# A graph network's first layer norm: order of statistics, low parts and one-hots, and the number of identity matmuls

## The edit

After the gates' transpose TensorE does 6 identity matmuls instead of 24. VectorE takes both tiles' layer norm statistics before it reads the gates' transposed maximum, and makes its weighted one-hots of group 0 after its low parts of XT and mix_v. ScalarE makes the squared one-hots ahead of the gates' exponential, rounds one quarter of mix_v before the high part of XT instead of two, and leaves its weighted one-hots until all of mix_v is rounded. GpSimd makes one source one-hot instead of two ahead of the powers, and the other three after mix_v's low parts.

```diff
@@ TensorE
             transpose(take("gateT")[:, 0:P], gmax[:, 0:1].broadcast_to([P, P]), ident[:, :])\
                 .then_inc(full_of("gateT"), 1)
-            keep_warm(24)
+            keep_warm(6)
             to_features("xT0", XN, LN_IN0)
@@ VectorE
             dve.wait_ge(dst_ready, 1)
+            for t in range(NT):
+                dve.wait_ge(x_loaded[t], 16)
+                ln_stats(LN_IN0, t, X)
             filled(dve, "gateT")
             v.tensor_reduce(gmax[:, 1:2], bank("gateT")[:, 0:P], AX.X, ALU.max).then_inc(read_of("gateT"), 1)
             stored(dve, "gateT")
             v.tensor_scalar(gmax[:, 2:3], gmax[:, 1:2], 0.0, -1.0, ALU.max, ALU.mult).then_inc(gate_neg, 1)
-            for t in range(NT):
-                dve.wait_ge(x_loaded[t], 16)
-                ln_stats(LN_IN0, t, X)
             for t in range(NT):
                 ln_apply(LN_IN0, t, X, XN)
...
-            weighted_hots(0, range(2))
             for t in range(NT):
                 turned_low("xT0", XT, t)
             weight_low("mix_v")
+            weighted_hots(0, range(2))
@@ ScalarE
-            act.wait_ge(gate_neg, 1)
-            s.activation(ew[:, 1, :], ew[:, 0, :], ACT.Exp, bias=gmax[:, 2:3]).then_inc(gate_exp, 1)
             act.wait_ge(consts, IOTA_CONST)
             act.wait_ge(dst_ready, 1)
             squared_hots(0, 1)
-            for c in range(2):
+            act.wait_ge(gate_neg, 1)
+            s.activation(ew[:, 1, :], ew[:, 0, :], ACT.Exp, bias=gmax[:, 2:3]).then_inc(gate_exp, 1)
+            round_quarter(quarter("mix_v", 0))
+            turned_high("xT0", XT)
+            for c in range(1, 4):
                 round_quarter(quarter("mix_v", c))
             weighted_hots(0, range(2, EG))
-            turned_high("xT0", XT)
-            for c in range(2, 4):
-                round_quarter(quarter("mix_v", c))
             weight_high("mix_k")
@@ GpSimd
             pool.wait_ge(dst_ready, 1)
-            source_hots(0, range(2))
+            source_hots(0, range(1))
             rsqrt(LN_IN0)
-            source_hots(0, range(2, EG))
             weight_low("mix_v")
+            source_hots(0, range(1, EG))
             weight_low("mix_k")
```

## The computation

```python
edge_index = jnp.stack([src, dst])
edge_index_t = jnp.stack([src, dst], axis=1)
xn = _layernorm(x, axis=-1)                 # (x - mean) / sqrt(var + eps), 256 x 512
x = x + _L0_gnn_ref(xn, edge_index, L0_gnn_weight, L0_gnn_bias) \
      + _L0_mix_ref(xn[None], L0_mix_Wq, L0_mix_bq, L0_mix_Wk, L0_mix_bk, L0_mix_Wv, L0_mix_bv, L0_mix_Wp, L0_mix_bp)[0]
...
# second graph network, on the edge weights (weighting_gate):
m = jnp.maximum(jnp.max(weighting_gate), jnp.float32(0.0))
exp_e = jnp.exp(weighting_gate - m)
row_sum = jax.ops.segment_sum(exp_e, src, num_segments=n_nodes)
```

## Baseline

| | |
|---|---|
| Median of 3 runs | 366.95 us (364.99 to 367.45) |
| Profiled execution | 363.99 us |
| Its span in the profile | 362.2 us |
| TensorE matmul (PE) busy | 343.3 us, 95% |
| VectorE (DVE) busy | 232.1 us, 64% |
| ScalarE (ACT) busy | 193.9 us, 54% |
| GpSimd (POOL) busy | 196.1 us, 54% |
| Chain that ended last | PE 83%, DVE 9%, ACT 2%, issue 2%, DMA 1%, POOL 1% |

### Its profile

How to read it: one execution, slowest core, us unless ns; L and a number is a source line. 1 busy time by engine, 2 the same in 40 slices (tenths; PEclk the granted TensorE clock), 3 DMA queues, 4 the chain that set the end, 5 groups by cost and what they waited for, 6 DMA issues and landing times.

```text
span 362.2 us, 6820 instructions
## 1 busy us (share of the span) xinstructions
PE 343.3 (95%) x2429; PEld 306.5 (85%) x2429; DVE 232.1 (64%) x436; ACT 193.9 (54%) x456; POOL 196.1 (54%) x172
## 2 busy tenths in 40 slices
PE   8999999999999899989878999989999999799996
PEld 8889898679888699978767699969999898799884
DVE  3999987734485612488898881355448757879700
ACT  4999548637993222273066991258156752457300
POOL 4899266125897330116136997069056970659910
PEclk9999999989999999999999999999999999899999
DMA  7970240029967250000039966145223660312000
GB/s 241 339 243 1 49 134 2 0 66 294 381 204 171 51 118 0 2 0 2 0 107 307 345 194 197 48 148 162 71 67 116 200 213 20 111 49 76 1 29 29
DMA packets 24403, 43.33 MB, mean 120 GB/s; under 512 B 3634, under 2 KB 3634, under 8 KB 24370
## 3 DMA queue, kind: packets, MB, share of 16 engines
q1 hardware_dynamic: 24082, 42.85, 37.9%
q10 hardware_dynamic: 288, 0.05, 0.1%
HBM read 42.37 MB, written 0.52 MB: 118 GB/s over the span
## 4 chain that ended last, share of the span: by engine, by line
PE 83%; DVE 9%; ACT 2%; issue 2%; DMA 1%; POOL 1%; SPq 1%; POOLq 0%; DVEq 0%
PE bank L542 15%; PE bank L529 10%; PE bank L549 7%; PE bank L533 5%; PE bank L824 4%; PE bank L836 4%; PE bank L514 4%; PE bank L838 3%; PE bank L803 3%; PE bank L692 3%; PE bank L520 2%; PE bank L519 2%; PE bank L518 2%; PE bank L715 2%; PE bank L609 2%
## 5 line engine op out<-in xcount | busy, mean ns | idle before, releaser
L1936 POOL TENSOR_TENSOR wl<-wraw,wh 128x512 fp32r<-128x512 f32 x123 | 166.0, 1350 | 71.1 <-ACT wh L1644 62.4
L1644 ACT CAST wh<-wraw 128x512 fp32r<-128x512 f32 (+1 forms) x136 | 78.3, 626 | 16.0 <-PE bank L533 5.2
L542 PE MATMUL bank<-XT,wh 128*128 128x256 f32 x208 | 52.2, 289 | 1.2 <-POOL wl L1936 1.2
L542 PE MATMUL bank<-XT,wl 128*128 128x256 f32 x208 | 51.3, 284 | 0.0
L542 PEld LDWEIGHTS bank<-XT,wh 128*128 128x128 f32 x208 | 40.2, 193 | 1.7 <-issue 1.0
L542 PEld LDWEIGHTS bank<-XT,wl 128*128 128x128 f32 x208 | 40.2, 193 | 0.0
L1926 POOL TENSOR_TENSOR rstd<-ve,half 128x1 f32<-128x1 f32 x14 | 8.5, 608 | 52.8 <-DVE ve L1101 52.7
L1720 ACT ACTIVATE PR<-bank,nmax 128x256 f32<-128x256 f32 (+1 forms) x64 | 29.4, 475 | 3.1 <-DVE nmax L1260 2.8
L1267 DVE COPY PT<-bank 128x512 f32<-128x512 f32 (+1 forms) x32 | 20.2, 650 | 16.3 <-PE bank L824 16.3
L549 PE MATMUL bank<-XT,wh 128*128 128x256 f32 x208 | 28.8, 283 | 0.0
L549 PEld LDWEIGHTS bank<-XT,wh 128*128 128x128 f32 x208 | 26.6, 191 | 0.0
(11 more groups left out here) (295 smaller groups left out, 784.3 us busy)
## 6 DMA issues: line engine op xcount, KB each, us to landing
wraw<-in_weights SPq DMA_DIRECT2D x88, 256.0 KB, 3.6
wraw<-in_sp_w SPq DMA_DIRECT2D x22, 256.0 KB, 4.5
wraw<-in_ffn_w SPq DMA_DIRECT2D x20, 256.0 KB, 5.8
wraw<-in_tm_w SPq DMA_DIRECT2D x16, 256.0 KB, 6.5
rslot<-in_rows SPq DMA_DIRECT2D x9, 256.0 KB, 6.7
X<-in_x SPq DMA_DIRECT2D x2, 256.0 KB, 3.2
router_w<-in_routers SPq DMA_DIRECT2D x1, 512.0 KB
out<-ZN SPq DMA_DIRECT2D x2, 256.0 KB, 2.0
```

What stands on the lines that cost most here:

```text
L542: mm(ps[:, f * N:(f + 1) * N], part[:, token(2 * (j % 2) + f)], src[0][:, c, :], start=begin, stop=False, skip_group_check=True)
L1644: s.copy(parts(k)[0], raw(k, choice)).then_inc(high_done, 1)
L1936: g.tensor_tensor(lo, raw(k, choice), hi.bitcast(F32), ALU.subtract).then_inc(low_done[0], 1)
```

## A guess before measuring

The prediction took TensorE (95% busy) to bound the kernel. Of a start 3.3 us earlier, GpSimd would give back most, leaving 27.3 - 25.9 = 1.4 us at edge group 1: 365.4 us, range 363.4 to 366.9.

## On the chip

The edit cost 0.51% of the run time.

The changed kernel took 367.82 us (median of 20 runs, 365.56 to 369.73) against 365.66 us for the kernel before in the same comparison: ratio 1.0051, 95% interval 1.0029 to 1.0073. By this ratio it is slower by about 1.9 us.

The account below looks back on a forecast made before the run.

Parts of the forecast that it names:

- 1.4 us of gain: At edge group 1: begun at 27.3 us before, at 25.9 after, when GpSimd's next four one-hots are done.
- The start: Kernel start: second tile of XN at 8.1 us, transposes done near 8.8, 3.3 us earlier; mix_v ending some 4 us earlier.
- GpSimd as the limit: Between mix_v and edge group 1: GpSimd's reordered work gives most back, mix_k's low parts ending at 21.5 against 21.40.
- nothing later on the chain takes it back: After edge group 1: the chain, nearly all TensorE, holds nothing that would take back the remaining 1.4 us.
- The way to a slower time that the prediction named: Early matmuls, mix_k stalling: TensorE back at 0.24 us per pass for several microseconds, about 368.5 us; no separate chance given.

## Review

### Why the prediction was wrong

It said 365.4 us for a kernel before of 366.95 us, from 1.4 us of gain (which would be 365.55) and with a range up to 366.9. Measured were 367.82 us against 365.66, a loss of 0.5% (0.3 to 0.7).

**The start came nearly as forecast.** The prediction put the second tile of XN, the normalised rows, at 8.1 us; it was written at 8.03, and the transposes of XN into XT ended near 8.7, with 18 identity matmuls fewer in their way. The first weight product behind them (mix_v) ended 2.8 us earlier and not 4, since ScalarE took up XT only at 9.23.

**GpSimd as the limit was right, the gain behind it too large.** GpSimd makes the low parts of the weights (what is left of a quarter when its rounded high part is subtracted) and the one-hots of the edges' sources. The prediction put the low parts of mix_k at 21.5, the source one-hots of edge group 1 at 25.9, and so 1.4 us of gain at edge group 1. They ended at 22.03 and 26.73: the last low part of mix_v, put at 12.1, had ended only at 12.98, as GpSimd waited twice for ScalarE's rounding (2.02 and 0.74 us). Edge group 1 began at 26.78 instead of 27.10. That is 0.32 us of gain, about as much as two executions of an unchanged start differed by (27.10 and 26.81). GpSimd, whose work was only reordered, came out 0.8 us later than before and not level with it.

**The step that failed is "nothing later on the chain takes it back".** It took TensorE's chain of before for granted, put every later loss at nothing, and left out how near VectorE stood behind it. VectorE's weighted one-hots for edge group 4 (a group is four chunks of edges, summed by one run of matmuls) ended 1.36 us before TensorE began that group. In the changed kernel GpSimd's later low parts (until 35.09 instead of 34.78) held VectorE's one-hots of group 3 until 36.6, 0.3 us later, so those of group 4 began 0.31 us later, while GpSimd's low parts of the next weight (mix_p) began 0.20 us earlier. These 0.5 us put three one-hots instead of one beside a low part, at 1.5 us each instead of 0.40. The eight took 5.97 us instead of 3.79, TensorE stood still for 1.2 us, and edge group 4 began at 49.75 instead of 48.47.

**This is the main cause of the slower time, as far as the traces show it: 1.27 us at the second layer norm, of about 1.9.** With one wait more, which makes GpSimd begin mix_p's low parts behind those one-hots, the eight took 2.67 us, edge group 4 began at 48.29, and the trace was 0.14 us ahead of the kernel before at the second layer norm instead of 1.27 behind. A second trace of the changed kernel had the same overlap, with 1.39 us lost at that point. The loss is carried on by the loads of the expert weights, which begin when the routing behind that layer norm is known (79.35 us instead of 78.07), and in the changed kernel's trace it is still 1.40 us near 157 us.

The Trainium skill, "SBUF — State Buffer", section "SBUF: two separate sides", says that VectorE and GpSimd share one pair of ports as an exclusive lock: a VectorE operation in a two-port mode, or one with two SBUF inputs against a GpSimd operation that reads SBUF, and a GpSimd operation wait for each other, and whichever starts first holds the pair for its whole instruction. The times agree with such a lock: a one-hot beside a low part took 1.5 us, the length of the low part and a little more, and the low part took 1.33 to 1.42 us against 1.27 to 1.29 with no one-hot beside it. That the one-hots are operations of this kind, no run here shows by itself.

**The way to a slower time that the prediction named was true of the edit and not of the changed kernel's start.** It feared that TensorE falls to its slow pace without the identity matmuls, and gave 368.5 us for it; that the measured time came near is luck, as it came by another way. In the kernel before, 6 identity matmuls instead of 24 cost 0.85% (0.54 to 1.16): TensorE idled 2.6 us, the granted clock averaged 0.58 in the stretch after it, and the first six passes of mix_v took 2.90 us instead of 1.63. In the two traces of the changed kernel the clock was 1.00 from 9 to 72 us; XT came 2.9 us earlier there, and the gap was 1.65 us. So in these runs the smaller number of identity matmuls needs the earlier XT.

**What remains.** With the wait alone the kernel took 366.19 us where the kernel before took 364.89, ratio 1.0028 (1.0005 to 1.0052). With the wait and six identity matmuls in the 1.65 us gap the ratio was 0.9995 (0.997 to 1.002), where the changed kernel on the same chip was at 1.0109 (1.0057 to 1.0161). Part of the rest is stretches at half clock and waits for routed weights later in the kernel, which differ from one execution to the next: TensorE waits 1.5 us near 164 us in every trace, and behind it the granted clock was 0.79 between 164 and 172 us in the changed kernel's trace, 1.00 in those of the kernel before and of the kernel with both edits; between 72 and 80 us it was 0.79 in these two and 1.00 in the changed kernel. Whether the early gap causes such stretches is not shown. An extra operation of 0.41 us in the kernel before left its first 70 us as they were and still measured 1.005 (1.0024 to 1.0076), for a reason that stays open, so not every half per cent of this kernel has its reason in the stage that was edited. Even with both losses gone, the earlier start brings no measured gain: 0.2 us at the second layer norm, as edge group 1 still waits for GpSimd's one-hots.

### What to carry to other kernels

When work is moved earlier on one engine, look at every operation of VectorE that will then run beside one of GpSimd, and at how far it ends before it is needed: here half a microsecond of shift cost 2.2 us on VectorE, because each one-hot that was caught waited out a whole low part. An engine that is only reordered can still set the pace. To put GpSimd's one-hots back into its waits was no cure here: its next low parts then ran beside other one-hots of VectorE, and the kernel took as long (ratio 1.0052). A wait of its own, where the engine would catch a neighbour whose result is due first, did take the overlap away. Identity matmuls that look like waste should go only where the work behind them really moves up; whether filling the gap that stays gains time by itself, these runs do not settle.

### What the runs showed of the hardware

The two engines took turns by whole instructions, one one-hot for each low part: VectorE's eight one-hots took 2.67 us with no low part beside them, 3.79 with one caught, 4.88 with two and 5.97 with three, 1.1 us more for each. GpSimd paid little for it: its low parts of mix_p took 1.27 to 1.31 us with no one-hot beside them and 1.33 to 1.58 with one.

TensorE's granted clock fell to half after gaps of 2.6 and 2.2 us with no or nearly no matmul (0.58 over 13.1 to 16.5 us, 0.50 over 20 to 23 us), but not after one of 1.65 us in the changed kernel's two traces. That draws no safe line: after a wait of 1.5 us near 164 us it fell in the changed kernel's trace (0.79 over 164 to 172 us) and not in that of the kernel before (1.00).
